# One matrix split per step, five products of 128 rows, an earlier maximum and matmuls on constants in a two-block attention and expert kernel

## The chip, the cores and the metric

The kernel runs on one core of a Trainium2 chip. The metric is the device time of one execution in microseconds (us).

## The reference

```
h = patch_embedding(x)                    # 32 images, 49 patches of 3840 features -> 192
h = concat(h, txt)                        # 81 tokens of 192 an image
h = h + attn(layernorm(h))                # block 0: 12 heads of 16
z = layernorm(h)                          # block 1, an encoder layer with experts
z = z + attn2(ln1(z))
t = ln2(z); logits = t @ gate + b         # 8 experts, the best 2, softmax of the two logits
out = h + z + sum over the two of cw * (gelu(t @ w1[e] + b1[e]) @ w2[e] + b2[e])
```

Attention is qkv product, scores, softmax over keys, weighted sum of values, output projection with bias. Everything is float32 outside; inside, matmuls take pairs of 16-bit parts, high and low, of each float32 operand, so one product of a weight and an activation is three matmuls (high x high, high x low, low x high) for each chunk of the 192 features.

## The kernel before

The work runs in three stages: the embedding (up to about 95 us), 64 image steps of attention (32 images in block 0, then the same 32 in block 1, up to about 860 us), and 28 tiles of 256 rows through the experts (the rest).

The attention stage is a software pipeline that every engine runs with the same step numbers, `pipeline(eng, step, turn, split)`. In step n TensorE (PE) does, in this order: the scores of image n-2 once more with the maximum subtracted (transposed, L1285 and L1287, written to ps_s), the transposes of the outputs o of image n-3 (L1300, once `att_done` of image n-4 is there), the q and k products of image n (L1312, 6 groups of 6 matmuls: 2 chunks of 96 features by 3 part pairs), the plain scores of image n-1 (L1322), its values V (L1327, 6 matmuls of 192 columns), then, once the maxima of n-1 are there, their transposes (L1348), the weighted sum AV of image n-2 (L1357 and L1359, 24 matmuls of 33 and 17 columns, once p_lo is there), the transposes of the normalised image n+1 (L1367), and the output projection of n-3 (L1390). In block 1 the transposes for the gate, the logits (L1374) and the ranks (L1383, L1384) stand between.

VectorE (DVE) takes, in its order: the residual add of image n-4 (L1009), statistics (L1032 to L1053), the low part of oT (L1047), in block 1 the routing of earlier images (`experts`, then `place_rows`, whose last five operations make the addresses of the scatter), then k_low and q_high of image n-1 (L1065, L1067), the maximum over keys (L1070), the values in two parts (L1075, L1077; `v_ready`), qm (L1081, from the maxima's transposes), the q and k parts of image n, the outputs of n-2 (L1094 to L1100) and aT of n+1 (L1106, or L1111 and L1113 in block 1).

ScalarE (ACT) does the two exponentials (p_hi L740, probs L748), the copy of oT between them (L743), the normalisation xn (L725, L728), the copy hi of q and k (L761) and that of aT (L786). GpSimd (POOL) does, in block 0, the norm of image n+1 (L595 to L598) ahead of p_lo (L640, four operations), and in block 1 the root for routing, p_lo, the residual add, and the scatter of rows. Each engine works through its list in order; semaphores tie them.

In block 0, after six steps, eight pairs of steps carry `split(e)`: between the two steps of a pair ScalarE writes the high parts of both matrices of expert e (L796, L797) and VectorE the low parts (L1119). The queue of SyncE (SP) loads expert e+1 once both low parts are written (`lo_ready`).

Of the kernel before, what the change touches and what calls it, by code (L numbers as in the profile page):

```python
# [5 lines left out]
ALU = mybir.AluOpType  # L6
# [12 lines left out]
DIM = 192  # L19
# [47 lines left out]
CONSTS = 6  # L67
ROUTE_LOADS = 11
# [20 lines left out]
def build(nc, t):  # L89

    with ExitStack() as ctx:
# [11 lines left out]
        minus_one = sb("minus_one", [128, 1])  # L103
        eps = sb("eps", [128, 1])
# [17 lines left out]
        affine_x = sb("affine_x", [KX, 2, CHUNKS])  # L122
        lower = sb("lower", [KX, 1])
# [16 lines left out]
        with ExitStack() as embedding:  # L140
# [3 lines left out]
            w_qk = tmp("w_qk", [KC, BLOCKS, CHUNKS, 2, GROUPS, 128])  # L144
            w_v = tmp("w_v", [KC, BLOCKS, CHUNKS, DIM])
# [18 lines left out]
        with ExitStack() as attention:  # L164
# [7 lines left out]
            xn = tmp("xn", [SEQ, 2, DIM])  # L172
            w_qk16 = tmp("w_qk16", [KC, BLOCKS, 2, CHUNKS, 2, GROUPS, 128], F16)
            w_v16 = tmp("w_v16", [KC, BLOCKS, 2, CHUNKS, DIM], F16)
            w_p16 = tmp("w_p16", [KC + 1, BLOCKS, 2, CHUNKS, DIM], F16)
            slot_rows = tmp("slot_rows", [128, 3])
# [11 lines left out]
            a32 = tmp("a32", [KC, CHUNKS, SEQ])  # L188
            aT = tmp("aT", [KC, 2, 2, CHUNKS, SEQ], F16)
# [159 lines left out]
        whole_in = sem("whole_in")  # L349
# [23 lines left out]
        def pipeline(eng, step, turn, split=None):  # L373
# [6 lines left out]
            if split:  # L380
                with eng.Fori(begin, begin + EXPERTS) as pair:
                    step(0, pair * 2, 0, None)
                    split(pair - begin)
                    step(0, pair * 2 + 1, 1, None)
                begin += EXPERTS
# [69 lines left out]
        def _(sp):  # L455
# [28 lines left out]
            def load_expert(e):  # L484
                sp.dma_start(w1_whole[:, :, :], t["e1"][e]).then_inc(whole_in, 16)
                sp.dma_start(w2_whole[:, :, :], t["e2"][e]).then_inc(whole_in, 16)

            load_expert(0)
            for name, tile in (("affine", affine), ("gate", w_gate), ("before", before), ("iota", iota),
                               ("region", region), ("dest", dest), ("padding", padding), ("jota", jota),  # L490
                               ("affine_x", affine_x), ("lower", lower), ("b1", b1_in)):
                sp.dma_start(tile[:], t[name]).then_inc(route_in, 16)
            with sp.Fori(1, EXPERTS) as e:
                sp.wait_ge(lo_ready, e)
                load_expert(e)

            sp.wait_ge(lo_ready, EXPERTS)
# [42 lines left out]
        def _(pool):  # L540
# [3 lines left out]
            nc.gpsimd.memset(minus_one[:, :], -1.0).then_inc(consts, 1)  # L544
            nc.gpsimd.memset(eps[:, :], EPS).then_inc(consts, 1)
# [83 lines left out]
            def step(b, n, p, known):  # L629
# [51 lines left out]
        def _(act):  # L681
# [37 lines left out]

            def normalize(block, i, p):  # L720
# [7 lines left out]
                nc.scalar.activation(xn[:, p], stream[:, i, :], ACT.Identity,  # L728
# [4 lines left out]
            def step(b, n, p, known):  # L733
# [40 lines left out]
                if j is not None:  # L774
# [6 lines left out]
                    last.then_inc(rows_filled, 1)  # L781
                if image(b, n, known, -1):
                    act.wait_ge(aT_ps, count(-1))
                    src = ps_a[0:KC, 0:CHUNKS * SEQ].rearrange("k (c s) -> k c s", c=CHUNKS)
                    if image(b, n, known, -1)[0] == 0:
                        nc.scalar.copy(aT[:, 1 - p, 0], src).then_inc(aT_hi_ready, 1)  # L786
                    else:
                        for c in range(CHUNKS):
                            last = nc.scalar.activation(a32[:, c], src[:, c], ACT.Identity,  # L789
                                                        bias=affine[:, 0, 1, c:c + 1], scale=affine[:, 0, 0, c:c + 1])  # L790
                        last.then_inc(a32_ready, 1)

            def split(e):

                act.wait_ge(whole_in, e * 32 + 32)
                nc.scalar.activation(w1_parts[:, e, 0], w1_whole[:, :, :], ACT.Copy, scale=W_SCALE)  # L796
                nc.scalar.activation(w2_parts[:, e, 0], w2_whole[:, :, :], ACT.Copy, scale=W_SCALE).then_inc(hi_ready, 1)  # L797
# [5 lines left out]
            pipeline(act, step, turn, split)  # L803
# [39 lines left out]
        def _(dve):  # L843
# [126 lines left out]
            def place_rows(i, p):  # L970
# [6 lines left out]
                nc.vector.tensor_reduce(slot_f[:, p], placed[:, p], AX.X, ALU.add).then_inc(place_step, 1)  # L977
                if not isinstance(i, int) or i >= 2:
# [17 lines left out]
            def step(b, n, p, known):  # L996
# [62 lines left out]
                if j is not None:  # L1059
                    experts(j, q)  # L1060
                if k is not None:
                    place_rows(k, p)
                if image(b, n, known, 1):
# [4 lines left out]
                        .then_inc(operands, 1)  # L1068
                    dve.wait_ge(s_ps, count(1))
# [8 lines left out]
                                            ALU.subtract).then_inc(v_ready, 1)  # L1078
                    dve.wait_ge(operands, count(1))
# [24 lines left out]
                if found and found[0] == 0:  # L1104
                    dve.wait_ge(aT_hi_ready, count(-1))
                    nc.vector.tensor_tensor(aT[:, q, 1], ps_a[0:KC, 0:CHUNKS * SEQ]  # L1106
                                            .rearrange("k (c s) -> k c s", c=CHUNKS),
                                            aT[:, q, 0], ALU.subtract).then_inc(aT_ready, 1)
                elif found:
# [3 lines left out]
                    nc.vector.tensor_tensor(aT[:, q, 1], a32[:, :], aT[:, q, 0], ALU.subtract).then_inc(aT_ready, 1)  # L1113

            def split(e):

                dve.wait_ge(hi_ready, e + 1)
                for whole, parts in ((w1_whole, w1_parts), (w2_whole, w2_parts)):
                    last = nc.vector.scalar_tensor_tensor(out=parts[:, e, 1], in0=whole[:, :, :], scalar=W_SCALE,  # L1119
                                                          in1=parts[:, e, 0], op0=ALU.mult, op1=ALU.subtract)  # L1120
                last.then_inc(lo_ready, 1)
# [7 lines left out]
            pipeline(dve, step, turn, split)  # L1129
# [97 lines left out]
        def _(pe):  # L1227
            pe.wait_ge(small_in, 48)
            pe.wait_ge(consts, 5)
# [48 lines left out]
            def step(b, n, p, known):  # L1278
# [26 lines left out]
                if found:  # L1305
# [3 lines left out]
                    for a in range(2):  # L1309
                        for g in range(GROUPS):  # L1310
                            for i, (w, x, c) in enumerate(parts):
                                last = pe.matmul(ps_q[:, (a * GROUPS + g) * SEQ:(a * GROUPS + g + 1) * SEQ],  # L1312
                                                 w_qk16[:, found[0], w, c, a, g, :], aT[:, p, x, c, :],
                                                 start=(i == 0), stop=(i == len(parts) - 1))
                    last.then_inc(qk_ps, 1)
                found = image(b, n, known, 1)
                if found:
# [8 lines left out]
                    for i, (x, w, c) in enumerate(parts):  # L1326
                        last = pe.matmul(ps_v[0:SEQ, 0:DIM], aT[:, q, x, c, :], w_v16[:, found[0], w, c, :],  # L1327
                                         start=(i == 0), stop=(i == len(parts) - 1))
# [16 lines left out]
                if found:  # L1345
                    pe.wait_ge(max_ready, count(1))
# [15 lines left out]
                if image(b, n, known, -1):  # L1362
# [3 lines left out]
                    for c in range(CHUNKS):  # L1366
                        last = pe.transpose(ps_a[0:KC, c * SEQ:(c + 1) * SEQ], xn[:, q, c * KC:(c + 1) * KC],  # L1367
# [223 lines left out]
```

## Time and profile before

| what | us |
|---|---|
| median of 3 runs | 1090.12 (1088.7 to 1090.88) |
| the profiled execution's own time | 1090.47 |
| its span, first to last instruction | 1088.7 |
| busy: PE, PE weight loads, DVE, ACT, POOL | 868.1, 767.4, 719.8, 465.2, 440.1 |
| mean granted clock of TensorE | 0.623 of 2.4 GHz |

The profile is one execution, recorded by the hardware. Busy time is a sum over a span with several stages, so a share says little of what ends last in one of them; a granted clock of 0.50 is 1.2 GHz and one of 1.00 is 2.4 GHz. Idle time is put down to the wait that came last.

### The profile page before, as it was taken

What the parts mean: (1) busy time and instruction counts of PE and PEld (TensorE: products, weight loads), DVE (VectorE), ACT (ScalarE), POOL (GpSimd) and SP (SyncE); (2) the same over time, 40 slices, a digit from 0 to 9 for tenths busy, and PEclk for the clock granted to TensorE, in tenths of its full rate; (3) what the DMA queues carried; (4) which work ended last, traced back from release to release, by engine and by line L of the source; (5) the groups of instructions that cost most, each with busy time, mean ns of one, the idle gap of its engine ahead of it and who ended that gap; (6) DMA issues with size and microseconds to landing.
All of it is one profiled execution on the core that took longest, in us unless ns stands there. A gap on an engine that the chain in (4) does not pass through costs nothing. (4 is left out here: it accounts for less than half of the span.)

```text
span 1088.7 us, 28052 instructions
## 1 busy us (share of the span) xinstructions
PE 868.1 (80%) x9980; PEld 767.4 (70%) x9980; DVE 719.8 (66%) x2341; ACT 465.2 (43%) x919; POOL 440.1 (40%) x772
## 2 busy tenths in 40 slices
PE   7863977777779997998778888778875189999994
PEld 7763866666668886887667777767764168888883
DVE  6484666666666665667777777777775456666662
ACT  1041333434333333455544455544443146666652
POOL 1022432332233336245555445555445214444443
PEclk9895555555555555555555555555555589999997
DMA  8971211111110000000000000001000524444422
GB/s 266 240 174 35 63 52 51 51 51 51 54 47 0 0 0 9 2 2 12 10 28 14 9 9 28 9 9 31 11 11 15 157 57 70 68 68 70 69 29 28
DMA packets 42558, 53.31 MB, mean 49 GB/s; under 512 B 14137, under 2 KB 34684, under 8 KB 42460
## 3 DMA queue, kind: packets, MB, share of 16 engines
q1 hardware_dynamic: 29815, 41.24, 13.3%
q0 software_dynamic: 11136, 9.55, 6.3%
q10 hardware_dynamic: 1541, 1.62, 0.5%
q8 instruction: 43, 0.70, 0.3%
q14 instruction: 23, 0.19, 0.1%
HBM read 37.65 MB, written 13.50 MB: 47 GB/s over the span
## 5 line engine op out<-in xcount | busy, mean ns | idle before, releaser
L1312 PE MATMUL ps_q<-aT,w_qk 96*128 96x81 f16 x2304 | 170.6, 271 | 2.2 <-DVE aT L1106 2.1
L1312 PEld LDWEIGHTS ps_q<-aT,w_qk 96*128 96x128 f16 x2304 | 166.1, 147 | 2.9 <-DVE aT L1106 2.9
L640 POOL TENSOR_TENSOR p_lo<-probs,p_hi 81x243 f16<-81x243 f32 x256 | 156.8, 643 | 26.7 <-ACT probs L748 26.7
L669 POOL DMA_INDIRECT out<-ys,picked x56 | 86.6, 1547 | 137.9 <-ACT ys L830 126.7
L1357 PEld LDWEIGHTS ps_v<-values,p_hi 81*81 81x81 f16 x768 | 108.4, 187 | 32.6 <-POOL p_lo L640 23.1
L1357 PE MATMUL ps_v<-values,p_hi 81*81 81x33 f16 x768 | 114.3, 232 | 18.1 <-POOL p_lo L640 14.7
L1359 PE MATMUL ps_v<-values,p_lo 81*81 81x17 f16 x768 | 113.2, 219 | 0.0
L1359 PEld LDWEIGHTS ps_v<-values,p_lo 81*81 81x81 f16 x768 | 110.6, 190 | 0.0
L1070 DVE TENSOR_REDUCE mpad<-ps_s 81x12 f32<-81x972 f32 x64 | 74.4, 1163 | 49.7 <-PE ps_s L1322 49.7
L740 ACT ACTIVATE p_hi<-ps_s 81x972 f16<-81x972 f32 x64 | 62.4, 975 | 93.1 <-PE ps_s L1287 90.6
L1195 DVE TENSOR_TENSOR hs<-h,hs 128x512 f16<-128x512 f32 x84 | 55.2, 681 | 63.0 <-ACT hs L821 63.0
L595 POOL TENSOR_TENSOR veps<-mv_x,eps 81x1 f32<-81x1 f32 x32 | 8.0, 251 | 209.3 <-DVE mv_x L1051 209.3
L1348 PE MATMUL ps_a<-ident,mpad 81*128 81x81 f32 x192 | 42.7, 360 | 60.1 <-DVE mpad L1070 60.1
L1431 PE MATMUL ps_s<-x_hi,w 128*128 128x256 f16 x336 | 85.7, 280 | 6.0 <-DVE x_both L1190 5.5
L1348 PEld LDWEIGHTS ps_a<-ident,mpad 81*128 81x128 f32 x192 | 27.1, 213 | 79.4 <-DVE mpad L1070 79.4
L1327 PE MATMUL ps_v<-w_v,aT 96*81 96x192 f16 x384 | 75.7, 367 | 0.0
L1390 PE MATMUL ps_o<-w_p,oT 97*81 97x192 f16 (+1 forms) x384 | 74.5, 365 | 0.0
L656 POOL DMA_INDIRECT routed<-rows,slot x64 | 65.3, 1020 | 18.5 <-issue 16.4
L1300 PE MATMUL ps_o<-ident,o 81*96 81x81 f32 x128 | 31.2, 347 | 51.5 <-DVE stream L1009 40.5
L619 POOL TENSOR_TENSOR veps_t<-mv_t,eps 81x1 f32<-81x1 f32 x32 | 6.0, 187 | 162.5 <-DVE mv_t L1053 162.5
L789 ACT ACTIVATE a<-ps_a,affine 96x81 f32<-96x81 f32 x64 | 23.1, 410 | 107.4 <-PE ps_a L1367 107.4
L748 ACT ACTIVATE probs<-ps_s 81x972 f32<-81x972 f32 x64 | 63.1, 986 | 0.0
(228 smaller groups left out, 2203.4 us busy)
## 6 DMA issues: line engine op xcount, KB each, us to landing
pixT<-in_pixT SPq DMA_DIRECT2D x16, 392.0 KB, 9.6
w_whole<-in_e SPq DMA_DIRECT2D x8, 768.0 KB, 4.4
pix<-in_pix SPq DMA_DIRECT2D x16, 360.0 KB
picked<-routed SPq DMA_DIRECT2D x28, 194.0 KB, 2.8
w_whole<-in_e SPq DMA_DIRECT2D x8, 576.0 KB, 5.3
w_center<-in_w_center SPq DMA_DIRECT2D x5, 576.0 KB, 6.5
out<-stream SPq DMA_DIRECT2D x4, 486.0 KB
picked<-routed SPq DMA_DIRECT2D x28, 64.0 KB, 2.5
```

The lines of the kernel that those rows point to most:

```text
L640: last = tt(p_lo[:, p, r], probs[:, r], p_hi[:, p, r], ALU.subtract)
L656: nc.gpsimd.indirect_dma_start(out=t["routed"], out_offset=bass.IndirectOffsetOnAxis(ap=slot[:, p, k:k + 1], axis=0), in_=rows[:, p, k, :] ...
L669: nc.gpsimd.indirect_dma_start(out=t["out"], out_offset=bass.IndirectOffsetOnAxis(ap=picked[:, u, s, 1:2].bitcast(U32), axis=0), in_=ys[:, ...
L748: nc.scalar.activation(probs[:, :, :, :], scores, ACT.Exp, scale=HEAD ** -0.5 / A_SCALE ** 2)\
L1070: nc.vector.tensor_reduce(mpad[:, q, :, :, HEAD].rearrange("q g r -> q r g"), ps_s[0:SEQ, :, 0:GROUPS * SEQ].rearrange("q r (g k) -> q r g ...
L1312: last = pe.matmul(ps_q[:, (a * GROUPS + g) * SEQ:(a * GROUPS + g + 1) * SEQ], w_qk16[:, found[0], w, c, a, g, :], aT[:, p, x, c, :], star ...
L1327: last = pe.matmul(ps_v[0:SEQ, 0:DIM], aT[:, q, x, c, :], w_v16[:, found[0], w, c, :], start=(i == 0), stop=(i == len(parts) - 1))
L1348: last = pe.transpose(ps_a[:, MAX_AT + gg * SEQ:MAX_AT + (gg + 1) * SEQ], mpad[:, q, gg].rearrange("q r d -> q (r d)"), ident[0:SEQ, 0:SEQ])
L1357: pe.matmul(ps_v[0:SEQ, h * AV:(h + 1) * AV], p_hi[:, p, r, g, :], values[:, p, h, :], start=True, stop=False)
L1359: last = pe.matmul(ps_v[0:SEQ, h * AV:h * AV + HEAD + 1], p_lo[:, p, r, g, :], values[:, p, h, 0:HEAD + 1], start=False, stop=True)
L1390: last = pe.matmul(ps_o[0:SEQ, 0:DIM], oT[0:k, x, c, :], w_p16[0:k, found[0], w, c, :], start=(i == 0), stop=(i == len(parts) - 1))
L1431: last = pe.matmul(bank[:, m * WIDE:(m + 1) * WIDE], w1[0:k, bass.ds(first + at, 128)], x, start=(i == 0), stop=(i == len(steps) - 1))
```

## The change

It has five parts.

1. The expert weights: `split` goes, and `piece` of a step takes its place. ScalarE writes the high part of one matrix a step (w1 of expert e in one step, w2 in the next), behind the copy of q and k, and VectorE the low part of it one step later, between q_high and the maximum. Each matrix has its own load semaphore and is loaded once its own low part is written.
2. Five products: the 192 features are cut into 128 and 64, and the 64 are stored twice, one below the other. The second chunk's activation operand holds the high part in its upper and the low part in its lower 64 rows, so high weight x (high + low) is one matmul of 128 rows. A q, k or v product is 5 matmuls (four of 128 rows, one of 64) instead of 6 of 96 rows. For this w_qk and w_v have 128 rows with the upper 64 doubled, the normalisation writes columns 128 to 191 twice (two activations instead of one), and the low part of aT is two VectorE operations.
3. Maxima first: on VectorE k_low, q_high (and the matrix split) stand ahead of the routing, and the last five operations of `place_rows` become `address_rows`, behind the values and ahead of qm.
4. Twelve matmuls on constants of ones per image of block 0 (`keep_busy`): six of 256 columns ahead of the wait for the maxima, four of 256 columns ahead of the wait for p_lo (the wait for the values comes ahead of these), two of 192 columns ahead of the projection. They write to PSUM areas that are overwritten afterwards.
5. Small: one more constant, one more small load, and the affine of ln1 with 128 rows.

```diff
-            if split:
-                with eng.Fori(begin, begin + EXPERTS) as pair:
-                    step(0, pair * 2, 0, None)
-                    split(pair - begin)
-                    step(0, pair * 2 + 1, 1, None)
+            step(0, FRONT, 0, FRONT, (0, 0))
+            step(0, FRONT + 1, 1, FRONT + 1, (0, 1))
+            with eng.Fori(begin + 1, begin + EXPERTS) as pair:
+                step(0, pair * 2, 0, None, (pair - begin, 0))
+                step(0, pair * 2 + 1, 1, None, (pair - begin, 1))
...
+            def load_expert(e, again=False):
+                if again:
+                    sp.wait_ge(lo_ready, 2 * e - 1)
+                sp.dma_start(w1_whole[:, :, :], t["e1"][e]).then_inc(whole_in[0], 16)
+                if again:
+                    sp.wait_ge(lo_ready, 2 * e)
+                sp.dma_start(w2_whole[:, :, :], t["e2"][e]).then_inc(whole_in[1], 16)
...
-                    nc.scalar.activation(xn[:, p], stream[:, i, :], ACT.Identity,
+                    nc.scalar.activation(xn[:, p, 0:KX], stream[:, i, 0:KX], ACT.Identity,
+                                         bias=nmr[:, p], scale=rstd[:, p])
+                    nc.scalar.activation(twice(xn[:, p, KX:]), again(stream[:, i, KX:]), ACT.Identity,
                                          bias=nmr[:, p], scale=rstd[:, p]).then_inc(xn_ready, 1)
...
+                if piece and not (isinstance(piece[0], int) and piece[0] == EXPERTS):
+                    e, m = piece
+                    act.wait_ge(whole_in[m], e * 16 + 16)
+                    nc.scalar.activation((w1_parts, w2_parts)[m][:, e, 0], (w1_whole, w2_whole)[m][:, :, :], ACT.Copy,
+                                         scale=W_SCALE).then_inc(hi_ready, 1)
...
-                if j is not None:
-                    experts(j, q)
-                if k is not None:
-                    place_rows(k, p)
                 if image(b, n, known, 1):
                     dve.wait_ge(parts_ready, count(1))
...
+                if piece and not (isinstance(piece[0], int) and piece == (0, 0)):
+                    e, m = (piece[0], 0) if piece[1] else (piece[0] - 1, 1)
+                    dve.wait_ge(hi_ready, e * 2 + (m + 1))
+                    stt(out=(w1_parts, w2_parts)[m][:, e, 1], in0=(w1_whole, w2_whole)[m][:, :, :], scalar=W_SCALE,
+                        in1=(w1_parts, w2_parts)[m][:, e, 0], op0=ALU.mult, op1=ALU.subtract).then_inc(lo_ready, 1)
+                if j is not None:
+                    experts(j, q)
+                if k is not None:
+                    place_rows(k, p)
+                if image(b, n, known, 1):
                     dve.wait_ge(s_ps, count(1))
...
+                if k is not None:
+                    address_rows(k, p)
+                if image(b, n, known, 1):
                     dve.wait_ge(operands, count(1))
...
-                    nc.vector.tensor_tensor(aT[:, q, 1], ps_a[0:KC, 0:CHUNKS * SEQ]
-                                            .rearrange("k (c s) -> k c s", c=CHUNKS),
-                                            aT[:, q, 0], ALU.subtract).then_inc(aT_ready, 1)
+                    nc.vector.tensor_tensor(aT[:, q, 1, 0], ps_a[0:KX, 0:SEQ], aT[:, q, 0, 0], ALU.subtract)
+                    stt(out=aT[:, q, 1, 1], in0=aT[:, q, 0, 1], scalar=slot_rows[:, 3:4], in1=ps_a[0:KX, SEQ:2 * SEQ],
+                        op0=ALU.mult, op1=ALU.add).then_inc(aT_ready, 1)
...
+            def keep_busy(block, out, count):
+                for _ in range(count if block == 0 else 0):
+                    pe.matmul(out, dense[:, 0:out.shape[0]], dense[:, 128:128 + out.shape[1]], start=True, stop=True)
+
+            full = ((0, 0, 0, KX), (0, 1, 0, KX), (1, 0, 0, KX), (0, 1, 1, KX), (1, 0, 1, TOP_K))
...
                 if found:
+                    keep_busy(found[0], ps_a[:, 0:256], 6)
                     pe.wait_ge(max_ready, count(1))
...
                 if image(b, n, known, 2):
+                    pe.wait_ge(v_ready, count(1) if found else count(2))
+                    keep_busy(b, ps_v[:, 0:256], 4)
                     pe.wait_ge(p_lo_ready, count(2))
-                    pe.wait_ge(v_ready, count(1) if found else count(2))
...
                     pe.wait_ge(oT_ready, count(3))
+                    keep_busy(b, ps_o[0:SEQ, 0:DIM], 2)
```

## Rows read from the trace of the kernel before

**Rows 1.** Busy time per stretch: span, five engines (instructions), clock, DMA share, GB/s.
```profile
333.70:418.50 84.80, 79.55 (x1038) 69.09 (x1036) 55.57 (x179) 30.02 (x55) 37.43 (x76) 0.50 0.00 0
481.00:783.20 302.20, 243.86 (x3006) 217.33 (x3004) 231.65 (x865) 153.63 (x342) 155.04 (x317) 0.50 0.05 15
871.30:878.10 6.80, 5.44 (x26) 3.91 (x27) 1.92 (x5) 2.14 (x4) 0.00 (x0) 0.50 0.73 166
878.10:881.50 3.40, 1.11 (x10) 0.79 (x8) 2.21 (x6) 1.51 (x3) 0.00 (x0) 0.99 0.21 54
885.00:900.00 15.00, 14.88 (x153) 13.48 (x152) 9.67 (x20) 8.11 (x16) 3.47 (x3) 1.00 0.14 15
```

**Rows 2.** The same view for L1070 alone, one reduction per image step.
```profile
147.00:333.70 186.70, 18.70 (x16) 0.50 0.14 52
333.70:418.50 84.80, 10.52 (x9) 0.50 0.00 0
...
481.00:783.20 302.20, 27.72 (x24) 0.50 0.05 15
```

**Rows 3.** Timeline of a plain step: start, duration, engine, line, [idle before <-releaser].
```profile
383.07 0.25 PE L1357 MATMUL ps_v<-values,p_hi 81*81 81x33 f16 x1 [0.39 <-POOL p_lo L640]
...
384.71 0.22 PE L1359 MATMUL ps_v<-values,p_lo 81*81 81x17 f16 x1
...
386.45 0.35 DVE L1009 SCALAR_TENSOR_TENSOR stream<-ps_o,stream 81x192 f32 x1
...
387.16 2.67 PE L1312 MATMUL ps_q<-aT,w_qk 96*128 96x81 f16 x36
...
388.08 0.32 DVE L1047 TENSOR_TENSOR oT<-ps_o,oT 96x162 f16<-96x162 f32 x1 [0.43 <-ACT oT L743]
388.32 0.17 DVE L1051 BATCH_NORM_AGGREGATE mv_x<-bn_x 81x2 f32<-81x6 f32 x1
...
388.48 0.31 DVE L1065 TENSOR_SCALAR k_low<-k_low,slot_rows 128x243 f16<-128x243 f16 x1
...
389.93 2.45 POOL L640 TENSOR_TENSOR p_lo<-probs,p_hi 81x243 f16<-81x243 f32 x4
...
390.25 1.17 DVE L1070 TENSOR_REDUCE mpad<-ps_s 81x12 f32<-81x972 f32 x1 [1.27 <-PE ps_s L1322]
```

**Rows 4.** Timeline of block 0, a step in which expert weights are split.
```profile
247.88 3.03 DVE L1119 SCALAR_TENSOR_TENSOR w<-w_whole,w 128x1536 f32 x2 [1.87 <-ACT w L797]
```

**Rows 5.** Timeline of block 1, one step and the next maxima.
```profile
646.02 0.67 PE L1348 MATMUL ps_a<-ident,mpad 81*128 81x81 f32 x3 [2.05 <-DVE mpad L1070]
646.26 0.35 DVE L1077 TENSOR_TENSOR values<-ps_v,values 81x192 f16<-81x192 f32 x1
...
651.08 0.35 DVE L1009 SCALAR_TENSOR_TENSOR inner<-ps_o,inner 81x192 f32 x1 [0.72 <-PE ps_o L1390]
...
654.46 0.17 DVE L977 TENSOR_REDUCE slot_f<-placed 81x2 f32<-81x16 f32 x1
...
654.98 2.45 POOL L640 TENSOR_TENSOR p_lo<-probs,p_hi 81x243 f16<-81x243 f32 x4
655.03 0.62 DVE L986 CAST slot<-slot_f 81x2 uint32<-81x2 f32 x1
...
656.17 0.74 DVE L1065 TENSOR_SCALAR k_low<-k_low,slot_rows 128x243 f16<-128x243 f16 x1
```

**Rows 6.** Timeline of TensorE, first expert tile, ahead of and behind a clock change.
```profile
873.06 0.42 PE L1431 MATMUL ps_s<-x_hi,w 128*128 128x256 f16 x1
873.28 0.42 PE L1431 MATMUL ps_s<-x_both,w 128*128 128x256 f16 x1
...
878.28 0.27 PE L1431 MATMUL ps_s<-x_hi,w 128*128 128x256 f16 x1
878.39 0.27 PE L1431 MATMUL ps_s<-x_both,w 128*128 128x256 f16 x1
```

**Rows 7.** DMA issues: what, queue, count, KB each, median us to landing.
```profile
w_whole<-in_e SPq DMA_DIRECT2D x8, 768.0 KB, 4.4
```

More of the change, by code:

```diff
@@ L142, in tmp @@
                 return embedding.enter_context(nc.sbuf_tensor(name, shape, F32))
-            w_qk = tmp("w_qk", [KC, BLOCKS, CHUNKS, 2, GROUPS, 128])
-            w_v = tmp("w_v", [KC, BLOCKS, CHUNKS, DIM])
+            w_qk = tmp("w_qk", [KX, BLOCKS, CHUNKS, 2, GROUPS, 128])
+            w_v = tmp("w_v", [KX, BLOCKS, CHUNKS, DIM])
             w_p = tmp("w_p", [KC + 1, BLOCKS, CHUNKS, DIM])
@@ L348, in build @@
         b2_in = sem("b2_in")
-        whole_in = sem("whole_in")
+        whole_in = [sem(f"whole_in{k}") for k in range(2)]
         hi_ready = sem("hi_ready")
@@ L371, in build, with pipeline @@
         block = ctx.enter_context(nc.Block())
-        def pipeline(eng, step, turn, split=None):
+        def pipeline(eng, step, turn):
             for n in range(-1, FRONT):
@@ L627, in root, with step @@
                 tt(rstd_t[:, i], rstd_s[:, p], ones[0:SEQ, 0:1], ALU.mult).then_inc(kept, 1)
-            def step(b, n, p, known):
+            def step(b, n, p, known, piece=None):
                 count = lambda lag: b * IMAGES + n - lag + 1
@@ L731, in normalize, with step @@
                                      bias=nmr_b[:, i], scale=rstd_b[:, i]).then_inc(inner_ready, 1)
-            def step(b, n, p, known):
+            def step(b, n, p, known, piece=None):
                 count = lambda lag: b * IMAGES + n - lag + 1
@@ L801, in turn @@
                 nc.scalar.activation(b1_16[:, 0], b1_in[:, :], ACT.Copy, scale=W_SCALE).then_inc(b1_hi_ready, 1)
-            pipeline(act, step, turn, split)
+            pipeline(act, step, turn)
             act.wait_ge(tables, 1)
@@ L994, in _, with step @@
             dve.wait_ge(consts, CONSTS)
-            def step(b, n, p, known):
+            def step(b, n, p, known, piece=None):
                 q = 1 - p
@@ L1112, in step @@
                     dve.wait_ge(aT_hi_ready, count(-1))
[L1113 to L1121, printed above, removed]
+                    nc.vector.tensor_tensor(aT[:, q, 1, 0], a32[:, 0], aT[:, q, 0, 0], ALU.subtract)
+                    stt(out=aT[:, q, 1, 1], in0=aT[:, q, 0, 1], scalar=slot_rows[:, 3:4], in1=a32[:, 1],
+                        op0=ALU.mult, op1=ALU.add).then_inc(aT_ready, 1)
             def turn():
@@ L1127, in turn @@
                                                op0=ALU.mult, op1=ALU.subtract).then_inc(b1_ready, 1)
-            pipeline(dve, step, turn, split)
+            pipeline(dve, step, turn)
             count = [0]
@@ L1325, in step @@
                     last.then_inc(s_ps, 1)
-                    for i, (x, w, c) in enumerate(parts):
-                        last = pe.matmul(ps_v[0:SEQ, 0:DIM], aT[:, q, x, c, :], w_v16[:, found[0], w, c, :],
-                                         start=(i == 0), stop=(i == len(parts) - 1))
+                    for i, (w, x, c, k) in enumerate(full):
+                        last = pe.matmul(ps_v[0:SEQ, 0:DIM], aT[0:k, q, x, c, :], w_v16[0:k, found[0], w, c, :],
+                                         start=(i == 0), stop=(i == len(full) - 1))
                     last.then_inc(v_ps, 1)
```

76 lines of the change are left out of this document (41 added, 35 removed).

## The prediction

> **What bounds the kernel now.** I read the windows first: in the plain part of block 0 TensorE is busy for 79.55 of 84.8 us, in block 1 for 243.86 of 302.2, and both run with a granted clock of 0.50, the lower level of 1.2 GHz; the expert tiles run at 1.00 [rows 1]. Then I counted the 64 max reductions of L1070, one per image step, to get periods: 16 in 186.7 us where expert weights are split (23.34 us a pair), 9 in 84.8 us without (9.42 each), 24 in 302.2 us in block 1 (12.59 each) [rows 2]. The embedding ahead and the expert tiles behind are touched by nothing but one larger load.
>
> The timeline of one plain step of block 0 [rows 3] shows the loop that sets its length. From the residual add L1009 (386.45) to the end of statistics L1051 (start 388.32) 1.87 us pass, in which VectorE idles 0.43 for ScalarE's oT; then GpSimd computes the next image's norm ahead of p_lo, which starts at 389.93 (+1.61) and takes 2.45; PE waits for it (0.39 idle) and runs the 24 narrow AV matmuls, first start 383.07, the last ending at 384.93. From that first start to the next L1009 3.38 us pass: 1.86 for AV (23 spacings of 71 ns and the last one's 0.22) and 1.52 of VectorE work (four output operations, aT). 1.87 + 1.61 + 2.45 + 0.05 + 1.86 + 1.52 = 9.36. So the loop runs VectorE, GpSimd, PE, VectorE, and PE, 94% busy, is just behind it.
>
> In a split pair VectorE idles 1.87 for ScalarE and then splits both matrices for 3.03, all ahead of L1009 [rows 4], on which PE's next oT transposes wait. Price: 23.34 - 2 x 9.42 = 4.5 us for each of 8 experts, 36 us.
>
> In block 1 the max reduction stands behind the routing on VectorE. k_low takes 0.74 there, where p_lo runs on GpSimd, and 0.31 in block 0, where it doesn't [rows 3, 5]; q_high, the like, stands behind it. PE waits 2.05 us for the maxima. p_lo, from 654.98 to 657.43, ends 6.35 us after its step's L1009 (651.08), but the values (L1077) end at 646.61, and the L1009 of that step lies one period of 12.59 before 651.08, at 638.49: 8.1 us [rows 2, 5]. So AV waits for the values, and these for the maxima.
>
> **The change, part by part.**
>
> *Split, one matrix a step.* Removed are the 36 us. Added: 1.5 us (half of 3.03) on VectorE in each of 16 steps, just ahead of the reduction. ScalarE's half was computed the step before, so VectorE no longer waits for it. The cover is VectorE's wait for the scores, 1.27 us in the plain step [rows 3]. If that cover were gone, 16 x 1.5 = 24 us would come back; what is queued behind the piece is the reduction, then values, then the AV matmuls. The loads are spread too: each matrix is freed by VectorE, loaded (4.4 us to landing [rows 7]) and wanted by ScalarE a step later.
>
> *Five products.* 36 QK matmuls take 2.67 us, 74 ns each [rows 3]; six fewer save 0.44, and one V product of 192 columns fewer some 0.18 (192/81 of 74 ns): 0.62 per image at the lower level, half of that at the upper. It counts only where PE ends last.
>
> *Twelve matmuls on constants.* Matmuls of 256 columns follow each other every 0.22 us at the lower level and 0.11 at the upper [rows 6]. Ten of them and two of 192 columns (0.16 and 0.08) take 2.5 us or 1.3 us per image. At the lower level some of it fills idle time (0.16 ahead of the maxima, 0.39 ahead of p_lo), the rest lies on PE's path: 9.36 - 0.62 + 2.5 - 0.55 = 10.7 us a step.
>
> *The clock.* Busy time alone does not bring the upper level: 94% busy in block 0 and the clock stays at 0.50. In the expert tiles it went to the upper level behind an unbroken run of 256-column matmuls (5.44 us busy in 871.3 to 878.1), fell in the pause behind it (1.11 busy of 3.4), and held at 1.00 once PE was busy 14.88 of 15 [rows 1]. After the change block 0 has, in PE's order, QK, scores, V, six wide matmuls, the maxima's transposes and four wide ones without a wait between them at the lower level: 2.2 + 0.4 + 0.9 + 1.3 + 0.6 + 0.9 = 6.3 us (30 and 5 products by 74 and 175 ns, ten constants by 0.22, two small groups estimated), against 4.1 now, and four of the five products use 128 rows. That looks like the run that raised the clock, so I take it to rise in the first steps and then to fall now and then, in the stretch of narrow AV matmuls and the waits around it; for three quarters of block 0 I take the upper level.
>
> The Trainium skill ("TensorE: Matmul & The Clock Gate", Part 1) says that the throttled state is the default and sustained matmul activity releases it; read against the busy column, block 0 would already be at the upper level and the constants would be pure cost, 1.3 us times 33 images, 43 us: 1090 - 36 + 43 - 49 + 1 = 1049 with the other terms of the sum below. The row of 0.50 at 94% busy does not agree, and decides.
>
> *The loop of block 0 at the upper level.* PE's share halves: AV 1.86 becomes 1.05 (24 x 35 ns and 0.2 drain; bounds 1.86 if nothing speeds up and 0.93 if all does). The score matmuls then end before L1009, ScalarE gets to oT earlier and the 0.43 idle goes: 1.87 becomes 1.5. VectorE has one more aT operation, +0.18. 1.5 + 1.61 + 2.45 + 0.05 + 1.05 + 1.70 = 8.36, that is 1.0 less than 9.36. In a split step VectorE reaches the values at 1.65 + 0.6 + 1.5 + 1.17 + 0.7 = 5.6 after L1009, the four wide matmuls behind them take 0.44, and AV starts at 6.05 instead of 5.6: 8.8 a step, 17.6 a pair. Sum: 8 pairs x (17.6 - 23.34) = -46; 14 plain steps x -1.0 = -14; a quarter of 33 steps at the lower level, where a step is 10.7 and only part of it falls in the slow time, +10. Block 0: -50.
>
> *Block 1, maxima first.* No constants here, clock 0.50. From L1009: routing ends its first part at 654.63, +3.55; with k_low and q_high moved ahead of it, at 0.6 for both because p_lo hasn't begun, +4.15; reduction 1.16, values 0.7: +6.0. p_lo ends at +6.35 and now ends last; AV starts at +6.4 instead of +8.1, for that is when the values end now. Everything behind AV is unchanged (12.6 - 8.1 = 4.5 us), so a step is 10.9 instead of 12.6: -1.7 x 24 = -41 [rows 2, 5]. Some eight steps at the block's ends have half of it or less, -6, and four steps with block 1's images and no constants gain PE's 0.6, -2. What is moved behind the values, five small operations of address_rows, delays qm: 1.5 us, qm at +7.9, and the transposes of xn wait for qm; AV ends at +8.05, so this is hidden by 0.15 us. If two of the five meet GpSimd there as they do now (L986 0.62; an operation of its size beside it takes 0.17) it costs up to 0.8 a step, 19 us: that is the weak end. ScalarE's normalisation in two pieces costs at most one activation more, and ScalarE is idle half of the time (153.63 of 302.2 busy). Block 1: -49.
>
> *Loads.* w_qk and w_v have 128 rows instead of 96, 0.48 MB more; at the pace of the expert matrix (768 KB in 4.4 us [rows 7]) 2.8 us if loads bound the embedding, nothing if not. I take +1, between them.
>
> Sum: the profiled execution's 1090.47 - 50 - 49 + 1 = 992.5; the median of the runs is 0.35 below that execution: **992 us**.
>
> **Rivals.** (a) The clock stays at 0.50 in block 0, the constants are only work: plain steps 14 x (10.7 - 9.42) = +18, pairs 8 x (21.4 - 23.34) = -16; with block 1 as above 1090.5 + 2 - 49 + 1 = 1044. For it: 0.50 at 94% busy. Against: the longer run of wide matmuls. (b) The clock holds at the upper level throughout: the +10 goes, 982; against it speak the narrow AV matmuls and waits in every step. (c) Block 1 finds another wait: qm behind address_rows, or VectorE itself, 231.65 busy of 302.2, which is 9.65 of a 10.9 step; half the gain, 1017. (d) Slower than before: a matrix lands late. ScalarE waits for it in order, ahead of its aT copy, and so does VectorE a step later, ahead of the reduction. With 16 pieces, each would have to be more than 6 us late to eat 98 us, so a landing of over 10 us instead of 4.4. The price at 7 us late is 16 x 7 = 112 us: 1104. Nothing in the rows suggests such a landing. (e) The reordering does nothing, since PE's dearer constants and the split's relief cancel in block 0 and GpSimd's chain holds block 1: 1090.
>
> **Chances.** Forecast with part of block 0 at the upper level (970 to 1008) 0.53, (b) 0.13, (a) 0.14, (c) 0.13, (d) 0.04, (e) 0.03. The likeliest gives 992. The range takes in (b), (c) and the near side of (a): 967 to 1040; its lower end is (b) with 30 steps 0.5 us shorter, since each of the loop's five terms is known to about 0.1. About 0.2% (2 us) is what the measurement can tell from no change: faster 0.93, within 0.2% 0.03, slower 0.04.
>
> **What would show it.** A granted clock well over 0.5 between 100 and 400 us; periods of L1070 near 8.4 plain, 17.6 a split pair and 10.9 in block 1; no wait of VectorE for ScalarE's split; PE's wait for the maxima gone from block 1 and its wait for p_lo in its place. Wrong would be: clock at 0.50 and plain steps above 10 us (a), or qm as PE's longest wait in block 1 (c).

## The result, and the profile after

The changed kernel takes 1076.54 us in the median of 4 runs (1070.78 to 1078.18) beside 1090.4 us of the kernel before: a ratio of 0.9866 (0.9828 to 0.9904), 1.3% faster. The forecast was 992 with a range of 967 to 1040, all of it below the measured time: the sign is right, and the gain of 14 us is a seventh of the 98 that were forecast. The profiled execution took 1076.24 us, with a span of 1074.4 and a mean granted clock of 0.646.

The windows of the kernel after, in the columns of [rows 1]:

```profile
150.00:330.00 180.00, 174.35 (x1920) 133.79 (x1918) 123.10 (x351) 78.94 (x128) 82.31 (x128) 0.56 0.16 54
330.00:420.00 90.00, 87.57 (x957) 67.45 (x957) 51.62 (x169) 29.76 (x56) 30.02 (x64) 0.56 0.00 1
480.00:780.00 300.00, 290.76 (x3164) 227.93 (x3162) 212.70 (x953) 177.89 (x395) 174.57 (x348) 0.50 0.05 16
885.00:900.00 15.00, 14.73 (x154) 13.36 (x153) 10.31 (x22) 9.45 (x19) 6.92 (x6) 1.00 0.45 73
```

PE is busy for 97% of all three stretches of attention, and the clock stays near the lower level: 0.56 in block 0, 0.50 in block 1. The same windows for the max reduction alone (now L1096) answer [rows 2]:

```profile
146.00:330.00 184.00, 19.73 (x17) 0.56 0.16 53
330.00:420.00 90.00, 9.34 (x8) 0.56 0.00 1
480.00:780.00 300.00, 31.54 (x27) 0.50 0.05 16
```

A plain step takes 90/8 = 11.25 us (9.42 before), a block 1 step 300/27 = 11.1 (12.59 before); measured from start to start of single reductions the means are 11.4 (10.4 to 11.8) and 11.2. Between the starts of the 64 reductions lie 63 periods. The first 35 of them (block 0 and the turn to block 1) grew from 366.4 to 388.0 us, and the last 28 shrank from 349.0 to 312.1. The forecast was -50 for block 0 and -49 for block 1; the changes are +21.6 and -36.9.

A plain step after, all of it at the lower clock (0.50); it answers [rows 3]. In 128x81 and the like the first number is the matmul's rows, the partitions over which it sums, and a `64*128` ahead of it stands for the weights, 64 rows by 128 columns:

```profile
389.19 0.35 DVE L1028 SCALAR_TENSOR_TENSOR stream<-ps_o,stream 81x192 f32 x1 [0.19 <-PE ps_o L1422]
...
389.96 3.49 PE L1341 MATMUL ps_q<-aT,w_qk 128*128 128x81 f16 x30
...
390.98 0.32 DVE L1066 TENSOR_TENSOR oT<-ps_o,oT 96x162 f16<-96x162 f32 x1 [0.60 <-ACT oT L761]
...
392.87 2.45 POOL L648 TENSOR_TENSOR p_lo<-probs,p_hi 81x243 f16<-81x243 f32 x4
...
393.75 1.17 PE L1356 MATMUL ps_v<-w_v,aT 128*81 128x192 f16 x5
...
393.88 1.17 DVE L1096 TENSOR_REDUCE mpad<-ps_s 81x12 f32<-81x972 f32 x1 [2.00 <-PE ps_s L1351]
...
394.86 1.46 PE L1303 MATMUL ps_a<-dense 128*128 128x256 f16 x6
...
396.52 1.06 PE L1303 MATMUL ps_v<-dense 128*128 128x256 f16 x4
...
401.02 0.35 DVE L1028 SCALAR_TENSOR_TENSOR stream<-ps_o,stream 81x192 f32 x1 [0.20 <-PE ps_o L1422]
```

Look at L1341: 30 matmuls take 3.49 us where 36 took 2.67 [rows 3]. V (L1356) takes 1.17 for five products; six took 1.18. So fewer products take longer. Everything else waits for PE: VectorE waits 2.00 us for the scores (1.27 before), and p_lo is ready at 395.32, but PE reaches the AV matmuls only behind the second group of constants, at 397.37. L1028 to L1028 is 11.83 us.

Where PE loses the time is seen in its weight loads (PEld), grouped by shape (150 to 400 us; count, busy us, mean ns, idle time ahead of them):

```profile
L1341 PEld LDWEIGHTS ps_q<-aT,w_qk 128*128 128x128 f16 x528 | 37.7, 130 | 8.5
L1341 PEld LDWEIGHTS ps_q<-aT,w_qk 64*128 64x128 f16 x132 | 13.3, 101 | 16.1
L1356 PEld LDWEIGHTS ps_v<-w_v,aT 64*81 64x81 f16 x22 | 3.1, 143 | 5.7 <-issue 5.7
```

The loads of 64 rows have 0.12 us (QK) and 0.26 (V) of idle time ahead of each, those of 128 rows 0.016. The starts of single matmuls from 220.77 us on say the same: the 128-row ones follow each other every 67 to 72 ns, the 64-row one starts 206 ns behind the one before it, and the next 128-row one 179 ns behind that. Before, the starts of the 36 stood 68 ns apart in the median. In the whole trace after, 380 of the 384 QK products of 64 rows start 200 to 210 ns behind the one ahead. Two ordinary spacings would be 136 ns; 385 are taken, 0.25 us too many (of which the next product gives 0.02 back), six times an image. In V the 64-row product starts 294 ns behind the one ahead instead of 160, 0.13 us more.

A split step, for [rows 4]:

```profile
210.50 2.12 POOL L603 TENSOR_TENSOR veps<-mv_x,eps 81x1 f32<-81x1 f32 x1 [6.79 <-DVE mv_x L1070]
...
210.82 1.75 DVE L1088 SCALAR_TENSOR_TENSOR w<-w_whole,w 128x1536 f32 x1
...
213.72 2.45 POOL L648 TENSOR_TENSOR p_lo<-probs,p_hi 81x243 f16<-81x243 f32 x4
```

VectorE no longer waits for ScalarE's split, as foreseen. But GpSimd's first norm operation, on one element per partition, lasts 2.12 us beside that split; in the plain step of 401 us it takes 0.26. p_lo starts 5.5 us behind its L1028 (208.21) instead of 3.5. In this kernel that costs nothing yet: PE, 97% busy, never waits for p_lo between 150 and 420 us, and the steps with a split are as long as the plain ones, 22.6 us a pair.

Block 1, for [rows 5]:

```profile
644.38 0.35 DVE L1028 SCALAR_TENSOR_TENSOR inner<-ps_o,inner 81x192 f32 x1 [0.61 <-PE ps_o L1422]
...
645.38 3.49 PE L1341 MATMUL ps_q<-aT,w_qk 128*128 128x81 f16 x30
...
646.45 0.34 DVE L1080 TENSOR_SCALAR k_low<-k_low,slot_rows 128x243 f16<-128x243 f16 x1
...
648.25 2.45 POOL L648 TENSOR_TENSOR p_lo<-probs,p_hi 81x243 f16<-81x243 f32 x4
...
649.30 1.17 DVE L1096 TENSOR_REDUCE mpad<-ps_s 81x12 f32<-81x972 f32 x1 [1.00 <-PE ps_s L1351]
...
650.77 0.35 DVE L1103 TENSOR_TENSOR values<-ps_v,values 81x192 f16<-81x192 f32 x1
...
651.18 0.14 PEld L1388 LDWEIGHTS ps_v<-values,p_hi 81*81 81x81 f16 x1 [0.23 <-DVE values L1103]
...
651.37 0.16 DVE L1005 CAST slot<-slot_f 81x2 uint32<-81x2 f32 x1
```

k_low takes 0.34 us instead of 0.74, the cast of the slots 0.16 instead of 0.62. PE's waits over block 1 (us in total, times, longest), first before (481 to 783.2 us), then after (480 to 780 us):

```profile
PE ps_a L1348 <- DVE mpad L1070: 46.9, 23, 2.6
```

```profile
PE ps_v L1388 <- POOL p_lo L648: 0.5, 1, 0.5
PE ps_a L1378 <- DVE mpad L1096: 0.2, 1, 0.2
```

The wait for the maxima went, as forecast; the wait for p_lo that was to take its place did not come. The maxima now wait 1.00 for the scores, which stand behind the long QK, so the values end last and AV starts 6.8 us behind its L1028 and not 6.4.

### The profile page after: what moved, and what is told of

It is laid out like the page before. It is cut to its first block and busy times, and to the rows that moved or that the text cites. A ratio compares the mean times of both kernels' runs of the same rounds, so it can differ in the third digit from the quotient of the medians.

```text
span 1074.4 us, 27956 instructions
## 1 busy us (share of the span) xinstructions
PE 954.6 (89%) x9902; PEld 771.6 (72%) x9902; DVE 682.4 (64%) x2405; ACT 491.1 (46%) x983; POOL 472.4 (44%) x773
## 5 line engine op out<-in xcount | busy, mean ns | idle before, releaser
L1341 PE MATMUL ps_q<-aT,w_qk 128*128 128x81 f16 (+1 forms) x1920 | 222.6, 262 | 2.5 <-DVE aT L1136 2.5
L1341 PEld LDWEIGHTS ps_q<-aT,w_qk 128*128 128x128 f16 (+1 forms) x1920 | 148.6, 125 | 74.6 <-DVE aT L1136 3.1
L1096 DVE TENSOR_REDUCE mpad<-ps_s 81x12 f32<-81x972 f32 x64 | 74.7, 1168 | 82.3 <-PE ps_s L1351 82.3
L603 POOL TENSOR_TENSOR veps<-mv_x,eps 81x1 f32<-81x1 f32 x32 | 34.7, 1084 | 201.8 <-DVE mv_x L1070 201.8
L1390 PE MATMUL ps_v<-values,p_lo 81*81 81x17 f16 x768 | 104.5, 213 | 0.0
L1390 PEld LDWEIGHTS ps_v<-values,p_lo 81*81 81x81 f16 x768 | 102.0, 177 | 0.4
L664 POOL DMA_INDIRECT routed<-rows,slot x64 | 67.1, 1048 | 18.6 <-issue 16.4
L1356 PE MATMUL ps_v<-w_v,aT 128*81 128x192 f16 (+1 forms) x320 | 75.1, 371 | 0.0
L832 ACT ACTIVATE h<-ps_s 128x512 f32<-128x512 f32 x84 | 49.2, 585 | 23.9 <-PE ps_s L1463 23.9
L1356 PEld LDWEIGHTS ps_v<-w_v,aT 128*81 128x81 f16 (+1 forms) x320 | 43.2, 170 | 21.8 <-issue 16.7
L809 ACT CAST aT<-ps_a 128x162 f16<-128x162 f32 x32 | 9.4, 294 | 103.7 <-PE ps_a L1398 103.7
L739 ACT ACTIVATE xn<-stream,nmr,rstd 81x128 f32 (+1 forms) x32 | 15.8, 493 | 87.3 <-POOL nmr L606 87.3
L838 ACT CAST hs<-h 128x512 f16<-128x512 f32 x84 | 51.9, 618 | 7.5 <-ACT h L832 0.8
```

Source lines behind the costliest of these rows:

```text
L664: nc.gpsimd.indirect_dma_start(out=t["routed"], out_offset=bass.IndirectOffsetOnAxis(ap=slot[:, p, k:k + 1], axis=0), in_=rows[:, p, k, :] ...
L1096: nc.vector.tensor_reduce(mpad[:, q, :, :, HEAD].rearrange("q g r -> q r g"), ps_s[0:SEQ, :, 0:GROUPS * SEQ].rearrange("q r (g k) -> q r g ...
L1356: last = pe.matmul(ps_v[0:SEQ, 0:DIM], aT[0:k, q, x, c, :], w_v16[0:k, found[0], w, c, :], start=(i == 0), stop=(i == len(full) - 1))
L1390: last = pe.matmul(ps_v[0:SEQ, h * AV:h * AV + HEAD + 1], p_lo[:, p, r, g, :], values[:, p, h, 0:HEAD + 1], start=False, stop=True)
```

## The experiments

Time is the median; each ratio is to the kernel before, run on the same chip. The last two columns are the profiled execution's first 35 and last 28 periods.

| run | us | ratio (95%) | clock | first 35 | last 28 |
|---|---|---|---|---|---|
| before | 1090.4 | 1 | 0.623 | 366.4 | 349.0 |
| after | 1076.5 | 0.9866 (0.9828-0.9904) | 0.646 | 388.0 | 312.1 |
| rows128 | 996.2 | 0.9136 (0.9108-0.9163) | 0.750 | 329.3 | 287.7 |
| rows66 (one run) | 998.9 | none | 0.738 | 331.2 | 291.1 |
| undo_five | 1026.7 | 0.9436 (0.9407-0.9465) | 0.700 | 340.0 | 304.2 |
| no_const | 1058.6 | 0.9708 (0.9683-0.9734) | 0.629 | 370.1 | 312.2 |
| rows128_no_const | 1018.1 | 0.9317 (0.9284-0.9350) | 0.693 | 353.2 | 288.9 |
| before_const | 1095.9 | 1.0042 (1.0015-1.0070) | 0.669 | 374.3 | 347.5 |
| before_max | 1045.9 | 0.9589 (0.9561-0.9616) | 0.628 | 366.5 | 302.3 |
| before_split | 1070.6 | 0.9818 (0.9799-0.9838) | 0.624 | 355.7 | 342.1 |
| rows128_moved | 979.7 | 0.8992 (0.8965-0.9019) | 0.765 | 311.1 | 290.1 |
| rows128_no_const_moved | 988.3 | 0.9080 (0.9053-0.9107) | 0.699 | 322.5 | 288.5 |
| rows128_const_all | 986.4 | 0.9056 (0.9029-0.9083) | 0.808 | 325.7 | 283.9 |
| rows128_moved_const_all | 972.9 | 0.8923 (0.8899-0.8948) | 0.834 | 312.4 | 276.1 |

Runs of undo_five lie between 1016 and 1032, of before_const between 1088 and 1102. The profiles of undo_five, rows128, rows128_const_all and rows128_moved_const_all are of their shortest runs (1016.4, 991.0, 983.1 and 965.7), so their clocks and periods flatter them somewhat.

**The fifth product on 128 rows**, which adds low weight x low activation of the last 64 features:

```diff
-            full = (..., (0, 1, 1, KX), (1, 0, 1, TOP_K))
+            full = (..., (0, 1, 1, KX), (1, 1, 1, KX))
```

> The changed kernel with one edit: the fifth product takes 128 rows (low weights, stored twice, by high and low parts of the last 64 features) instead of 64; it adds the product of low weight and low part for these features. Theory A, the 64-row product stalls TensorE (in the changed kernel it starts 205 ns after the one ahead and the next one 179 ns after it, where others follow at 68): 30 QK products fall from 3.49 us to about 2.2, a step of block 1 from 11.2 to about 10.75, where p_lo ends last, plain steps of block 0 by 1.3 us; about 1040 us. Theory B, loading 128 rows of weights is dear in itself: QK stays at 3.4 us or more, 1076 us.

It gained 80 us over the kernel after, more than twice the 36 that were expected of it. Its weight loads, in the columns used above:

```profile
L1341 PEld LDWEIGHTS ps_q<-aT,w_qk 128*128 128x128 f16 x750 | 50.0, 138 | 0.0
```

The idle time ahead of the loads is gone. Two QK groups of its timeline, one at either clock, with the step between them:

```profile
320.29 0.35 DVE L1028 SCALAR_TENSOR_TENSOR stream<-ps_o,stream 81x192 f32 x1
...
320.89 2.20 PE L1341 MATMUL ps_q<-aT,w_qk 128*128 128x81 f16 x30
...
328.63 0.35 DVE L1028 SCALAR_TENSOR_TENSOR stream<-ps_o,stream 81x192 f32 x1
...
329.28 1.27 PE L1341 MATMUL ps_q<-aT,w_qk 128*128 128x81 f16 x30
```

The 30 products, with twice the rows in every fifth, take 2.20 us at the lower and 1.27 at the upper clock. Its windows:

```profile
100.00:150.00 50.00, 41.31 (x716) 34.83 (x714) 36.15 (x115) 23.58 (x42) 25.59 (x48) 0.88 0.12 35
150.00:300.00 150.00, 123.55 (x1725) 104.47 (x1724) 111.54 (x319) 72.35 (x117) 77.06 (x120) 0.72 0.19 65
300.00:400.00 100.00, 79.97 (x1288) 68.39 (x1286) 68.06 (x224) 42.26 (x80) 49.37 (x90) 0.81 0.01 3
480.00:700.00 220.00, 188.76 (x2550) 164.65 (x2541) 180.53 (x798) 144.46 (x325) 140.62 (x282) 0.59 0.06 19
```

PE is less busy than in the kernel after, and the clock is higher: 0.72 to 0.88 in block 0, and 0.59 in block 1, where there are no constants. So the gap cost its own time and the clock; the expectation had the first and not the second.

**66 rows**, to tell a change of row count from the count of 64: `(1, 1, 1, 66)`, which adds two rows of that sum.

> The changed kernel with 66 rows in the fifth product (two of the repeated features add the product of low weight and low part). If the stall belongs to a product of exactly half the rows, QK takes 2.2 us as with 128 rows. If it belongs to any change of the row count between neighbours, QK stays at 3.5 us.

```profile
213.06 2.26 PE L1341 MATMUL ps_q<-aT,w_qk 128*128 128x81 f16 x30
```

No gap: at the lower clock the 66-row products start 67 to 71 ns behind their neighbours, and the time, of one run, is that of 128 rows. So what stalls is a product of 64 rows among products of 128, and not any change of rows; 65 rows, or fewer than 64, were not tried in this place. Both edits also give the fifth product the same activation operand as the fourth. That is not what removes the stall: in the kernel before, neighbouring products change operands too, and they stand 68 ns apart.

**Six products again**, the other parts of the change kept (they are added to the kernel before by the diffs of the other experiments here):

> The changed kernel with one part undone: six products of 96 rows again (and the normalisation, weights and aT of before). Theory A, the 64-row product is what took the gain: TensorE has six products more than the kernel with 128 rows in the fifth, at 68 ns or half, and one aT operation less on VectorE: 1005 to 1030 us. Rival, five products pay for themselves even so: 1076 or slower.

Five products as made cost 1076.5 - 1026.7 = 50 us, give or take some, as the runs spread over 16. With the fifth on 128 rows the same part gains 1026.7 - 996.2, some 30.

**Constants away**, with the fifth product on 64 and on 128 rows (`keep_busy` with a count of 0 in all three places):

> The changed kernel without the twelve matmuls on constants. Theory A, they are plain work at the lower level of the clock: granted clock 0.50 all through block 0, plain steps from 10.5 to about 9.5, split steps from 11.8 to about 11.3 because p_lo ends last there; about 1054 us. Theory C, the short spells at the upper level give back what they cost: 1076 us or slower.

> Both edits: 128 rows in the fifth product and no matmuls on constants. Theory A: the two gains lie in different blocks for the greater part and add up but for the split steps: about 1032 us, plain steps of block 0 9.2 us, block 1 10.75. Theory C: near the kernel with 128 rows and constants, 1040, or slower.

The windows of no_const, then of rows128_no_const:

```profile
150.00:300.00 150.00, 130.13 (x1445) 97.47 (x1444) 104.41 (x297) 66.48 (x109) 71.85 (x112) 0.50 0.18 61
300.00:400.00 100.00, 93.80 (x1055) 70.94 (x1055) 64.00 (x207) 37.90 (x70) 38.09 (x76) 0.50 0.02 7
```

```profile
150.00:300.00 150.00, 107.56 (x1482) 93.84 (x1480) 104.08 (x300) 65.55 (x108) 69.73 (x105) 0.59 0.18 61
300.00:400.00 100.00, 76.18 (x1087) 65.92 (x1084) 68.03 (x219) 40.45 (x75) 42.74 (x88) 0.64 0.02 7
```

With 64 rows the constants cost 18 us and raise the clock from 0.50 to 0.56; with 128 rows they gain 22 us and raise it from 0.6 to 0.72 and more. Their sign hangs on the fifth product. Without constants, too, the clock is 0.50 with the gaps and 0.6 without them. The time of no_const is near the expectation of plain work (1054); that of rows128_no_const is 14 us below the lower of its expectations, which did not have the rise of the clock to 0.6.

**Constants alone on the kernel before** (the three `keep_busy` calls and their array, as in the diff of the change):

> The kernel before with one part alone: the twelve matmuls on constants in block 0. Theory A: what kept the clock down in the changed kernel were the stalls around the 64-row products; with six products of 96 rows the run of wide matmuls is unbroken, the clock is at the upper level for half of block 0 and plain steps stay at 9.4 or fall: 1075 to 1092. Rival: 96 rows do not bring the clock up, plain steps are 10.6 and the kernel is 20 to 35 us slower than before.

The clock rises to 0.62 to 0.68 in block 0, as the first expectation had it, and yet nothing is gained: 5 us are lost. Plain steps range from 7.7 to 10.9 us; split pairs take 22.8 to 25.2.

**Maxima first alone**: on the kernel before, the lines of `experts` and `place_rows` behind q_high, `address_rows` behind the values.

```diff
-                if j is not None:
-                    experts(j, q)
-                if k is not None:
-                    place_rows(k, p)
                 if image(b, n, known, 1):
                     dve.wait_ge(parts_ready, count(1))
...
+                if j is not None:
+                    experts(j, q)
+                if k is not None:
+                    place_rows(k, p)
```

> The kernel before with one part alone: k_low and q_high ahead of the routing, the five address operations behind the values. As forecast: a step of block 1 falls from 12.6 to 10.9, block 0 stays, 1045 us. Rival: the five operations or a contention with GpSimd take half of it back: 11.7, 1068.

It gains 45 us, all of it in the last 28 periods, with steps of 10.8 us. The values end 6.0 us behind their residual add (608.55 us, L1011 of this run), p_lo ends at +6.4 and AV starts at +6.5; PE waits for p_lo 20 times between 480 and 700 us, 9.1 us in sum, and not for the maxima. That is the mechanism that was forecast.

**One matrix a step alone**, on the kernel before (the `piece` parts of the diff of the change):

> The kernel before with one part alone: one matrix split per step, ahead of the maxima. Theory D: VectorE's split holds up GpSimd's first norm operation by 1.9 us, a split step is 9.4 + 1.2, a pair 21.2 instead of 23.3: 1074 us. As forecast, without that hold-up: a pair 19.4, 1060 us or less.

It gains 19 us. A split pair takes 10.65 + 11.25 = 21.9 us, 1.4 less than before instead of 4.5, 11 us in sum. Of the rest, 7 us came in the last 28 periods, where every second step fell from 12.6 to 12.0 and the cast of the slots takes 0.37 us in the mean for 0.62; why it does is not shown. PE now waits 22.0 us for p_lo between 150 and 300 us (2.1 before). GpSimd's first two norm operations by line, in this run (busy us over 32, mean ns):

```profile
L601 POOL TENSOR_TENSOR rstd<-veps,half 81x1 f32<-81x1 f32 x32 | 28.4, 888 | 2.5
L600 POOL TENSOR_TENSOR veps<-mv_x,eps 81x1 f32<-81x1 f32 x32 | 21.6, 674 | 173.6 <-DVE mv_x L1055 173.6
```

Before they took 17.2 and 8.0 us: 24.8 us more over 16 split steps is 1.55 a step, as long as VectorE's piece (24.8 us over 16). So GpSimd loses what the piece takes, and p_lo comes that much later.

**The piece moved** on rows128, to just ahead of the AV outputs, when GpSimd has its norm and p_lo done:

```diff
-                if piece and not (isinstance(piece[0], int) and piece == (0, 0)):
-                    ...
                 if j is not None:
                     experts(j, q)
...
+                if piece and not (isinstance(piece[0], int) and piece == (0, 0)):
+                    ...
                 if image(b, n, known, 2):
                     dve.wait_ge(av_ps, count(2))
```

> The kernel with 128 rows in the fifth product and constants, with one edit: VectorE's split of one matrix stands ahead of the outputs of AV instead of ahead of the maxima. Theory D: the split, with two inputs from SBUF, holds up GpSimd's first norm operation, which takes 2.1 us beside it and 0.26 elsewhere, and so p_lo and AV. Then that operation is 0.26 in every step, and a split step falls by 1.9 less what the split now delays the outputs (up to 1.3): from 10.1 to about 9.4, 985 us. Theory E: it is VectorE's own 1.5 us that lengthens the split step: 996 us, no change.

> 128 rows in the fifth product, the split ahead of AV's outputs, no constants. If the move is worth the same 16 us without constants: 1002 us; if the constants' clock is worth more once GpSimd is not held up, less of it: 1010.

The GpSimd operation in rows128_moved (ns min, median, max):

```profile
L603 POOL TENSOR_TENSOR veps<-mv_x,eps x32: 188/263/393, 95.2 to 359.0; 81x1 f32<-81x1 f32 x32
```

It was 188/992/2127 in rows128. The 16 split steps fall from 20.6 to 18.6 us a pair, and the time by 16 us. Without constants the pair falls from 22.3 to 18.6 and the time by some 30 us, more than either expectation had, so that constants are then worth only 9.

**Constants in block 1 too**, on rows128 and on rows128_moved:

```diff
-                for _ in range(count if block == 0 else 0):
+                for _ in range(count):
```

> The kernel with 128 rows in the fifth product, with the twelve constants in block 1 too. If TensorE's clock is worth something there, steps fall from 10.2 to 9.8 (the clock is at the upper level for 0.6 instead of 0.2 of the time): 985. If VectorE and p_lo end last there, the constants fill waits and the time stays at 996; if they lie on TensorE's path at the lower level, steps are 11 us or more: 1020.

> 128 rows in the fifth product, the split ahead of AV's outputs, constants in both blocks. The two gains lie in different blocks and add up: 980 - 10 = 970 us.

The clock between 480 and 700 us goes from 0.59 to 0.71 and from 0.58 to 0.79, and the time falls by 10 and 7 us, to within 3 us of the expectations. The last is the fastest kernel: 972.9 us, 10.8% below the kernel before.

## Why the prediction was wrong

**Five products: the step that failed.** The prediction wrote "six fewer save 0.44, and one V product of 192 columns fewer some 0.18": -0.62 us an image. QK measured +0.82 and V -0.01: +0.81. The step took the 74 ns of 96-row matmuls for the price of a 64-row one, which takes 0.25 us too long among its neighbours. (74 ns also has the last matmul's tail in it; by the spacing of 68 six products are 0.41.) The loss lay on PE's path in both blocks (PE 97% busy) and took the clock with it: against the profile of rows128, which has no gap, it cost 59 us in the first 35 periods and 24 in the last 28, together 83, and 80 by the medians of all runs. The forecast missed by 1076.5 - 992 = 84.5; that the two are so near is in part luck, as said below.

A sign of the price stood in the trace of the kernel before. In the step of [rows 3] PE goes from the projection's 96 rows to score matmuls of 32 rows:

```profile
386.16 0.16 PEld L1285 LDWEIGHTS ps_s<-q_both,hi 32*81 32x81 f16 x4 [0.26 <-issue]
```

0.26 us that no engine's result explains, the same as ahead of the 64-row V product after. The Trainium skill ("TensorEngine Tiling (Array Packing)", Key Properties) says that a change of tiling mode drains TensorE, and its section When to Use Tiling lists a contraction of 64 as row tiling. The trace agrees: 206 and 179 ns at 64 rows, 68 at 66. That the stall is such a drain is inferred from the page; the runs show only that it hangs on the row count.

**Clock.** "Three quarters of block 0" at the upper level became a mean of 0.56, an eighth of the time at the upper level. The unbroken run of 6.3 us that the argument counted on held 7 gaps and QK at 3.49 us for 2.2. Without the gaps it was 0.72 to 0.88, 0.77 over 100 to 400 us, a little over half of the time at the upper level, still short of three quarters. That the gaps keep it low is shown by rows128 and by the pair without constants. But a run without gaps is not enough: before_max, with six products of 96 rows and no constants, stays at 0.50 in both blocks, and so does undo_five in block 1. Which property of the run decides is not shown. The Trainium skill ("TensorE: Matmul & The Clock Gate", Part 1) says that activity releases the throttle; read against the busy column, as the prediction tried it, this does not agree with the 0.50 at 97% busy in block 1, nor with rows128, where a lower busy share went with a higher clock, and the measurement decides.

**Constants.** The costs came as written: after, the wide ones start 0.213 us apart at the lower level and the last two 0.160, 10 x 0.213 + 2 x 0.160 = 2.45 us an image; in rows128 at the upper level 0.109 and 0.087, 1.26. (The groups of 1.46, 1.06 and 0.53 us above hold some 0.2 us of their last matmul's tail each.) What the constants are worth was not a term of its own: with them the time changes by +18 (64 rows), -22 (128 rows), -9 (with the piece moved) or +5 us (alone).

**Loop of block 0 at the upper level.** 8.36 us a plain step was forecast. The steps of rows128 and rows128_moved that lie wholly at the upper level, without a split, take 8.26 to 8.40 (reductions from 342.9 to 359.7 us), so the size of this term was right; rows128's plain steps at mixed clocks take 7.6 to 9.3, 8.5 in the mean. At the lower level 10.7 was forecast; the kernel after has up to 11.83, with QK and V 1.4 us dearer than the forecast had them. The 10.8 of before_const is no confirmation: it has six products, for which the same sum gives 11.3.

**Split.** A second step that failed. The wait for ScalarE went and the piece costs 1.55 us, as written. But "The cover is VectorE's wait for the scores" looked at the wrong engine: VectorE had that wait, but the piece holds GpSimd up, and where PE's own work is not longer, p_lo ends last. 17.6 us a pair was forecast; it was 22.6 after, where PE's own work hides the hold-up, 20.6 in rows128 and 18.6 with the piece moved. The prediction had read a like contention the other way round, k_low slower beside p_lo [rows 3, 5]. The Trainium skill ("GPSIMD Engine Reference", Specifications) says that GpSimd shares its SBUF interfaces with VectorE, with contention from VectorE instructions that have two SBUF inputs, as this piece has; the trace agrees, 0.26 against 2.12 us.

**Maxima first: right by itself.** -49 was forecast for block 1, with 10.9 us a step; alone it gave -45 and 10.8, and there k_low and q_high, p_lo as the last to end and the values came as written, and address_rows did not get in the way. In the kernel after it gave -37 and 11.2, with PE's longer QK ahead of the scores in place of p_lo.

**Loads.** +1 was forecast; the first reduction starts at 104.8 instead of 103.7 us. That settles nothing, since it starts anywhere from 102.0 to 106.1 us in runs that load the same. The larger expert matrix lands in 4.3 us, as before (4.4).

**The rivals.** (a), clock low, came closest in kind, but its 1044 has the saving of five products in it. (b) and (d) did not occur. (c) named two waits for block 1, and neither ended last in before_max; but block 1 did find another limit in the kernel after, PE itself. (e) was 14 us off in time and wrong in both halves: block 0 lost, block 1 gained. That rows128 lands at 996 beside a forecast of 992 is in part luck: block 0 gave -37 instead of -50, and block 1 -61 instead of -49, since the clock rises there too, which the forecast did not have. The two errors nearly cancel.

## What to carry to other kernels

Take a matmul's price from rows of its own shape, rows and neighbours included, not from its columns alone: a single 64-row product among 128-row ones cost more than the product that it saved, and filling up its rows cost nothing. Before an operation is moved into an engine's idle time, see what the other engine does there that shares memory access with it: here VectorE's idle time was GpSimd's critical time, which came to light only in the runs in which PE no longer ended last. A filler that keeps a clock up has no price of its own; measure it with and without the other parts of the change.

## What the hardware showed that was not expected

- At the lower clock, 64 rows between 128 rows: 206 + 179 ns instead of 2 x 68; 66 rows: 68 ns each.
- A tiny GpSimd operation can stand for as long as a VectorE operation on two SBUF tensors: 0.26 to 2.12 us beside one of 1.75 us.
- PE at 97% busy with the clock at 0.50 in block 1, and at 86% busy (188.76 of 220) at 0.59 without the gaps; but also 0.50 at 93% busy (204.02 of 220, before_max) without gaps, with products of 96 rows.
